# Score halves in three PSUM banks of their own, maxima in two slots, one bank for the value sums

## What was changed

In the first attention the ring `S` of three slots becomes a ring `M` of two slots (`S[0]`, `S[1]`) for the maxima and all other users except `st`. The `st` halves, one matmul each, go round three single banks `E` (the two halves of `S[2]`, and `A[1]`). The value sums of all units use `A[0]`, and `pv` of a unit waits for the copy `ao` of the unit before it, not of the one two before. The last batch row's routing pieces, which run in the next stage, keep the ring `S`.

```diff
-        self.order = Order({"S": 3, "A": 2, "C": 1, "P": 1, "L": 1, "V": 1, "X": 2})
+        self.order = Order({"M": 2, "S": 3, "A": 2, "C": 1, "P": 1, "L": 1, "V": 1, "X": 2})
+        self.E = (self.S[2][:, 0:512], self.S[2][:, 512:1024], self.A[1][:])
...
-                o.add("mxT", u - 1, ring="S")
+                o.add("mxT", u - 1, ring="M")
             if u < NU:
-                o.add("mx", u, *pieces[i], ring="S")
+                o.add("mx", u, *pieces[i], ring="M")
...
-                    pend.append(o.add("st", u, qh, kb, max(0, 128 * (kb - 4 * qh)), ring="S"))
+                    pend.append(o.add("st", u, qh, kb, max(0, 128 * (kb - 4 * qh))))
...
             for h in range(2):
-                free_half(p, pe, w, h)
-                te.matmul(S[s][:, 512 * h + c:512 * h + 512], K[0:121, h, 128 * kb:128 * kb + 128],
+                half = 2 * w.n - 2 + h
+                if half >= 3:
+                    pe.wait_ge(p.done("st"), half - 2)
+                te.matmul(p.E[half % 3][:, c:512], K[0:121, h, 128 * kb:128 * kb + 128],
...
-            if u > 1:
-                pe.wait_ge(p.done("ao"), u - 1)
+            if u:
+                pe.wait_ge(p.done("ao"), u)
...
-                        ins = te.matmul(A[u % 2][o:o + 9, c:256 * qh + 256], k.V[u // 8 % 2][:, kb, 2 * (u % 8) + h, :],
+                        ins = te.matmul(A[0][o:o + 9, c:256 * qh + 256], k.V[u // 8 % 2][:, kb, 2 * (u % 8) + h, :],
...
-                se.activation(k.P[(w.n - 1) % NP0][:, h, c:512], S[s][:, 512 * h + c:512 * h + 512], ACT.Exp, scale=SCALE0).then_inc(p.done("st").h, 1)
+                se.activation(k.P[(w.n - 1) % NP0][:, h, c:512], p.E[(2 * w.n - 2 + h) % 3][:, c:512], ACT.Exp, scale=SCALE0).then_inc(p.done("st").h, 1)
...
-            se.activation(k.oT[:], p.A[u % 2][:], ACT.Copy).then_inc(p.done("ao").h, 1)
+            se.activation(k.oT[:], p.A[0][:], ACT.Copy).then_inc(p.done("ao").h, 1)
```

More of the change, by code:

```diff
@@ L224, in more_room, with pieces @@
             self.xT.append(p.sb(st, f"xrT{q}", [128, 512]))
-    def pieces(self, o, b, h):
+    def pieces(self, o, b, h, ring):
         o.add("ln1", b, h)
@@ L232, in pieces @@
         yield
-        o.add("rT", b, h, ring="S")
+        o.add("rT", b, h, ring=ring)
         yield
-        self.slot["rl", b, h] = o.add("rl", b, h, ring="S").slot
+        self.slot["rl", b, h] = o.add("rl", b, h, ring=ring).slot
         yield
@@ L238, in pieces @@
         yield
-        self.slot["rk", b, h] = o.add("rk", b, h, ring="S").slot
+        self.slot["rk", b, h] = o.add("rk", b, h, ring=ring).slot
         o.add("rpos", b, h)
@@ L393, in order @@
         pend, tails = [], []
-        routes = {(b, h): self.route.pieces(o, b, h) for b in range(B - 1) for h in range(2)}
+        routes = {(b, h): self.route.pieces(o, b, h, "M") for b in range(B - 1) for h in range(2)}
         def maxima(u, i):
             if i == 0 and u > 0:
-                o.add("mxT", u - 1, ring="S")
+                o.add("mxT", u - 1, ring="M")
             if u < NU:
-                o.add("mx", u, *pieces[i], ring="S")
+                o.add("mx", u, *pieces[i], ring="M")
         pieces = [(qt, part) for qt in range(7, -1, -1) for part in range(qt // 4 + 1)]
@@ L414, in tail @@
             yield
-            o.add("oT", u, ring="S")
+            o.add("oT", u, ring="M")
             if u % 8 == 7:
@@ L418, in tail @@
                     yield
-                    o.add("aT", u // 8, k, ring="S")
+                    o.add("aT", u // 8, k, ring="M")
                     yield
-                    o.add("wo", u // 8, k, ring="S")
+                    o.add("wo", u // 8, k, ring="M")
         def attend(u):
@@ L440, in beside @@
                 for kind in NEXT.get((u % 8, step), ()):
-                    o.add(kind, b, ring="S" if kind in ("xnT", "kv", "kvT", "v", "cq", "ck") else None)
+                    o.add(kind, b, ring="M" if kind in ("xnT", "kv", "kvT", "v", "cq", "ck") else None)
             if n < 2 * B:
                 for kind, name, i in TURNS.get((u % 4, step), ()):
-                    o.add(kind, n // 2, n % 2, name, i, ring="S" if kind == "rope" else None)
+                    o.add(kind, n // 2, n % 2, name, i, ring="M" if kind == "rope" else None)
         def first(*kinds):
@@ L448, in first @@
                 if isinstance(kind, tuple):
-                    o.add(kind[0], 0, 0, *kind[1:], ring="S" if kind[0] == "rope" else None)
+                    o.add(kind[0], 0, 0, *kind[1:], ring="M" if kind[0] == "rope" else None)
                 else:
-                    o.add(kind, 0, ring="S" if kind in ("fuse", "xnT", "kv", "kvT", "v", "cq", "ck") else None)
+                    o.add(kind, 0, ring="M" if kind in ("fuse", "xnT", "kv", "kvT", "v", "cq", "ck") else None)
         first("fuse", "ln1", "ln2", "ln3", "ln4", "xnT", ("rope", "cq", 0), ("spin", "cq", 0), ("high", "cq", 0), "kv", ("rope", "cq", 1),
@@ L988, in exponentials @@
             o.add("R", ring="S")
-        one, two = (self.route.pieces(o, B - 1, h) for h in range(2))
+        one, two = (self.route.pieces(o, B - 1, h, "S") for h in range(2))
         beside = {0: (one, two), 1: (one, two), 2: (one, two), 3: (one,), 4: (one, two), 5: (one, two), 6: (one, one, one, two),
```

## The program it belongs to

```python
q = concat([q_content, rope(q_rope)]);  k = concat([k_content, rope(k_rope)])
scores = einsum('bhqd,bhkd->bhqk', q, k) / sqrt(40)
scores = where(causal, scores, -inf)
out = einsum('bhqk,bhkd->bhqd', softmax(scores), v)
x = x + merge_heads(out) @ W_o
```

## Baseline

| | us |
|---|---|
| median of 3 runs (lowest to highest) | 1501.97 (1499.68 to 1507.2) |
| the profiled execution's own time | 1499.18 |
| its span in the trace | 1497.4 |
| TensorE matmuls busy in the span | 1233.8 (82%) |
| VectorE busy | 1114.6 (74%) |
| ScalarE busy | 814.7 (54%) |
| GpSimd busy | 686.5 (46%) |

### One profiled run, no edit

One profiled execution on the slowest core, in us unless ns is written; L12 is line 12 of the kernel. 1 busy time (PEld: TensorE's weight loads), 2 busy tenths in 40 slices (PEclk: granted clock), 3 DMA queues, 4 the chain that ended last, 5 costly groups with the idle time before them and its releaser, 6 DMA issues.

```text
span 1497.4 us, 40070 instructions
## 1 busy us (share of the span) xinstructions
PE 1233.8 (82%) x14676; PEld 878.2 (59%) x14676; DVE 1114.6 (74%) x3616; ACT 814.7 (54%) x1971; POOL 686.5 (46%) x1042
## 2 busy tenths in 40 slices
PE   5489899997999988999987899679999898647780
PEld 2355545555455554555555899657777777546670
DVE  5588687887888878878775765548798988756666
ACT  1145455554555545555555465268887777326663
POOL 3023232333332432333323554457777787674664
PEclk9689999999999999999999999878887887569995
DMA  4665736557256472664771311011121112213335
GB/s 113 102 107 77 118 46 94 93 85 122 40 90 105 73 123 43 89 115 63 123 216 29 92 55 36 24 52 46 52 62 42 38 53 76 102 67 83 90 85 175
DMA packets 73893, 123.37 MB, mean 82 GB/s; under 512 B 17535, under 2 KB 46084, under 8 KB 72801
## 3 DMA queue, kind: packets, MB, share of 16 engines
q1 hardware_dynamic: 63896, 104.97, 36.9%
q0 software_dynamic: 7616, 13.59, 2.8%
q10 hardware_dynamic: 2184, 2.25, 0.8%
HBM read 30.40 MB, written 17.60 MB: 32 GB/s over the span
## 4 chain that ended last, share of the span: by engine, by line
PE 40%; DVE 29%; ACT 9%; POOL 8%; issue 6%; SPq 3%; DMA 3%; DVEq 1%; ACTq 0%; POOLq 0%
DVE first L843 6%; PE A L640 6%; PE S L1099 4%; DVE S L846 4%; PE S L622 4%; PE S L611 4%; SPq L529 3%; DVE tA L822 2%; POOL xq L1468 2%; PE S L1659 2%; PE A L1106 2%; DVE tB L823 2%; PE A L1670 2%; DMA Qp<-mT 2%; POOL big L897 2%
## 5 line engine op out<-in xcount | busy, mean ns | idle before, releaser
L727 ACT ACTIVATE P<-S 128x512 f32<-128x512 f32 (+3 forms) x768 | 330.4, 491 | 285.2 <-PE S L622 280.6
L622 PE MATMUL S<-Qp,Kp 121*128 121x512 f32 (+3 forms) x768 | 257.5, 395 | 37.0 <-DVE tB L823 10.7
L907 POOL TENSOR_SCALAR_AFFINE_SELECT P<-P 128x256 f32<-128x256 f32 x256 | 112.2, 441 | 373.6 <-ACT P L727 372.7
L846 DVE CUSTOM_DVE_ANT_0 S<-S,later 128x512 f32<-128x512 f32 (+3 forms) x512 | 238.9, 514 | 51.0 <-PE S L611 50.0
L611 PE MATMUL S<-Kp,Qp 120*128 120x512 f32 (+3 forms) x768 | 243.5, 390 | 30.8 <-DMA Kp<-big 16.6
L622 PEld LDWEIGHTS S<-Qp,Kp 121*128 121x128 f32 x768 | 138.1, 191 | 121.2 <-DVE first L843 22.8
L843 DVE TENSOR_REDUCE first<-S 128x1 f32<-128x512 f32 x256 | 164.3, 683 | 55.6 <-PE S L611 55.2
L611 PEld LDWEIGHTS S<-Kp,Qp 120*128 120x128 f32 x768 | 133.3, 194 | 112.6 <-issue 51.6
L640 PE MATMUL A<-P,V 128*9 128x256 f32 (+1 forms) x2816 | 175.7, 345 | 4.7 <-POOL P L907 3.9
L640 PEld LDWEIGHTS A<-P,V 128*9 128x9 f32 x2816 | 63.9, 90 | 70.4 <-issue 31.1
L1896 POOL TENSOR_TENSOR prod<-mid,kT 128x128 f32<-128x128 f32 x160 | 68.7, 465 | 56.6 <-ACT mid L1727 39.5
(11 more groups left out here) (358 smaller groups left out, 2566.6 us busy)
## 6 DMA issues: line engine op xcount, KB each, us to landing
Qp<-big SPq DMA_DIRECT2D x63, 256.0 KB
Kp<-big SPq DMA_DIRECT2D x62, 256.0 KB
Qp<-big SPq DMA_DIRECT2D x63, 128.0 KB
Kp<-big SPq DMA_DIRECT2D x62, 128.0 KB
xq<-xq SPq DMA_DIRECT2D x71, 72.0 KB
yb<-yq SPq DMA_DIRECT2D x8, 528.0 KB, 7.0
big<-in_w SPq DMA_DIRECT2D x4, 1024.0 KB, 10.1
big<-vt SPq DMA_DIRECT2D x32, 128.0 KB
```

The lines of the kernel that those rows point to most:

```text
L622: te.matmul(S[s][:, 512 * h + c:512 * h + 512], K[0:121, h, 128 * kb:128 * kb + 128], Q[0:121, h, 512 * qh + c:512 * qh + 512], start=True ...
L727: se.activation(k.P[(w.n - 1) % NP0][:, h, c:512], S[s][:, 512 * h + c:512 * h + 512], ACT.Exp, scale=SCALE0).then_inc(p.done("st").h, 1)
L846: ins = ve.tensor_tensor_reduce(out=of, in0=of, in1=k.later[:, 512 - n:512], scale=1.0, scalar=-3e38, op0=ALU.add, op1=ALU.max, accum_out= ...
L907: ge.affine_select(P[:, :, c:c + 128], P[:, :, c:c + 128], [[0, 2], [1, 128]], ALU.is_ge, 0.0, base=0, channel_multiplier=-1).then_inc(p.s ...
```

## A guess before measuring

The prediction took TensorE and VectorE, neither full, to hold each other up through one three-slot ring in the first attention. Of 63.4 us of waits about 36 return: 1502 - 36 is about 1466 us, 8 times in 10 between 1432 and 1503.

## On the chip

The kernel now needs 0.66% more time.

The changed kernel took 1515.9 us (median of 33 runs, 1504.35 to 1530.15), the kernel before 1505.23 us in the same sessions (33 runs, 1496.98 to 1518.32): a ratio of 1.0066, 95% interval 1.0048 to 1.0084. It is slower by about 10 us, where 36 us of gain were forecast. The ratio and its interval are worked out from the runs in the faster of the kernel's two states and need not equal the quotient of the medians.

A forecast was written before the change was run, and what follows sets the result against it.

The forecast's parts named there:

- it named only a maximum: First attention, ring of two slots: a maximum now waits for the slot two back; no size given.
- 63.4 us of TensorE's weight loads waiting for VectorE: First attention, score matmuls: 22.8 + 21.7 + 18.9 us of weight-load waits; somewhat over half, about 36 us, comes back.
- VectorE's 36 idle us of 200: First attention: VectorE, busy 164 of 200 us, soon is the limit; the rest of 63.4 us becomes waits for VectorE and ScalarE.
- The strongest way to the other side: First attention: long ScalarE jobs stall scores only three halves ahead; some 70 at 0.5 us, 35 us lost, about 1537 us.
- The shared value bank: First attention, value sums: should cost nothing, since the transpose of the earlier pair's sums already waits for the same copy.
- nothing changes after the attention: Stages after the first attention: no change in time expected.

## Looking back

### Why the prediction was wrong

The forecast was 1466 us, faster by 36 us; the kernel became slower, 1515.9 against 1505.23 us, a ratio of 1.0066 (1.0048 to 1.0084).

**Main cause: the ring of two slots for everything but the scores.** Three times in the attention the projection `ck` (the key content of the next batch row) now takes the slot of the transposed value sums, and TensorE waits 1.3 us until VectorE has read them. In the changed kernel's trace `ck` then ran at 1.2 GHz, 3.43 us for 1.88, and the copy of the rotated queries or keys, behind `ck`'s copy on ScalarE, came 4.9 us after its input and not 1.8. The three stretches took 101.7 us for 92.6 before, 9.1 of the 9.7 us by which the last value sum of the attention came later. With the transpose alone moved one step later, behind `ck`, they took 93.8 us, and the kernel's ratio fell from 1.0066 to 1.0030, about half of the loss; the same move in the kernel before did not help (1.0013, 0.9983 to 1.0043). The move also takes away a wait of 1.0 us that the transpose itself had for its slot, so the two waits are not told apart. Of the 3 us that each stretch lost, about half is the clock: in four kernels where `ck` ran at either level, its stretches differ by 1.3 to 1.6 us. The prediction gave up a slot of the ring without asking what waits for the slot two users back; it named only a maximum.

**The step that failed on the gain: 63.4 us of TensorE's weight loads waiting for VectorE, "somewhat over half to come back".** Weight loads run beside matmuls: before the change the two were busy 878.2 and 1233.8 us in a span of 1497.4 us. So the wait of a load is not yet idle time of the matmuls. Ahead of the score matmuls themselves (L622), TensorE waited far less for VectorE before the change (the waits of TensorE's matmuls, from 60 us to the attention's end):

```profile
PE S L622 <- DVE tB L823: 10.7, 17, 0.8
...
PE S L622 <- DMA Qp<-mT: 8.6, 9, 2.8
PE S L622 <- DVE first L843: 5.5, 20, 1.2
...
PE S L622 <- DVE big L804: 3.6, 6, 0.6
...
PE S L622 <- DVE mx L846: 1.9, 12, 0.2
```

Without the DMA, that is 10.7 + 5.5 + 3.6 + 1.9 = 21.7 us. Part of that lay in the units with rotations, which turn at the pace of VectorE, ScalarE and GpSimd: they took 27.5 us before and 27.4 after, and with half of GpSimd's subtractions left out 25.0 us, TensorE's work unchanged. What came back was 7.1 us, in thirteen plain intervals of 18 to 21 us from one unit to the next. And the waits did not go, they moved: from the first unit's negated maxima to the last value sum, TensorE's matmuls waited 46.7 us for VectorE before and still 41.0 us after, ahead of maxima, transposes and `ck` and no longer of scores, while their waits for ScalarE went from 4.0 to 16.5 us and those for the DMA of the negated maxima and of queries and keys from 9.7 to 19.9 us, in all from 64.3 to 80.8 us.

**VectorE's 36 idle us of 200 were read as room for the change.** They are a mean over units bound by the rotation's chain and units that are not; VectorE's wait for maxima went from 105.2 to 103.2 us only.

**The strongest way to the other side, long ScalarE jobs against a run-ahead of three halves, was real but small.** TensorE's waits after (L625 are the score matmuls, `A` the third score bank, L586 is `ck`):

```profile
PE S L625 <- DMA Qp<-mT: 18.5, 15, 4.1
...
PE A L625 <- ACT P L730: 11.2, 10, 1.5
...
PE S L625 <- ACT P L730: 5.0, 14, 0.5
PE S L586 <- DVE at L869: 3.9, 3, 1.3
```

11.2 + 5.0 = 16.2 us of score matmuls waiting for exponentials in 24 waits, where 35 us of loss in 70 were named. Only in the last unit, without maxima between the scores, does it show as lost time: 18.6 us for 16.5, and 17.0 us when this unit's scores were given five banks. The largest row is another wait: the scores of a new unit need its negated maxima by DMA. TensorE's matmuls waited 8.6 us for it before and 18.5 us after, and in the intervals between the negations of units 29, 30 and 31 alone 3.8 and 6.7 us; these two took 43.0 to 44.8 us in all five traces with the new ring and 39.5 to 41.6 in the three with the old. Only a third of these 2.9 us is a TensorE that comes sooner: from the issue of the DMA to the scores it was 4.0 and 5.8 us before and 5.1 and 6.6 us after. Why the DMA took about a microsecond longer there stays open. The last row is the three waits ahead of `ck`.

**The shared value bank cost nothing that could be seen, as predicted:** put alone into the kernel before, a ratio of 1.0015 (0.9991 to 1.0039).

**That nothing changes after the attention** is as far as the traces go true: the later stages took 681 to 693 us in all kernels, without order.

What stays open: with the `ck` stretches mended the kernel was still 0.3% above before. Units 29 to 31 and the last one account for 5 to 6 us, against which stand 7 us gained; what else the traces show are stretches at half clock that fell on other units in each execution, with the later transposes on the rotation units, which then took 114.8 us for 110.3. The granted clock from 100 to 800 us was 0.98 or 0.99 in three kernels with the old ring and 0.96 to 0.98 in the five with the new one, and no run here took that difference away by itself; whether it comes from the new waits is not shown.

### What to carry to other kernels

When a ring of PSUM slots is split by users, go through the list of work for each long user of a short ring and name what stood in its slot and who frees it; one pair in the wrong order, three times, outweighed all that the split gained. Count as recoverable only waits of the matmuls themselves, in units of work whose chain runs through TensorE: read the chain of one unit of each kind, not the busy share of a stretch that mixes them. An engine that is let loose runs to the next wait, here a DMA of maxima and a slot, and an idle TensorE can come back at half its clock.

### What the runs showed of the hardware

The clock fell to 1.2 GHz with no long pause of TensorE before it. Ahead of the third `ck` of the changed kernel it had waited 1.04 us before a transpose and 1.31 us before `ck`, the longest waits of its matmuls in the 14 us before; the lower clock (0.50 granted) made the projection 3.43 - 1.88 = 1.55 us longer. In the kernel with half of GpSimd's subtractions left out the third `ck` ran at full clock behind the same wait of 1.31 us. The Trainium skill, in "TensorE: Matmul & The Clock Gate", section "A second HAM failure mode: psum-queue depth-cycling", describes such short idles between groups of matmuls, in a kernel that cycles through PSUM banks, making the clock go back and forth; the trace agrees, with `ck` at either level in kernels that differ little.

A float32 matmul of 128 x 512 leaves two records 0.43 us apart, 0.86 us in all at full clock. Three of them put into an idle time of 1.3 us overran it by 1.2 us; fewer were not tried.

The small DMA of the negated maxima had no fixed time. For unit 30 after the change GpSimd issued it at 774.9 us, and the scores that waited for it began at 781.5 us, 6.6 us later; in the 3 us from the issue the DMA engines were 0.99 busy, at 408 GB/s. For unit 18 the scores began 2.5 us after the issue, with a DMA share of 0.01.
